# K made two sequences ahead, and two heads to 32 output rows of the product with V

## The chip, the cores and the metric

One NeuronCore of a Trainium2 chip runs the whole program. The metric is the device time of one execution in microseconds (us). The engines are TensorE (PE, with its weight loads shown as PEld), VectorE (DVE), ScalarE (ACT), GpSimd (POOL) and SyncE (SP, which here only issues DMAs).

## What is computed

One decoder layer over 16 sequences of 100 steps and width 256: a selective-scan mixer, then attention to a context of 361 rows per sequence, then a mixture of eight experts, each with a residual and a layer norm. The change lies in the attention:

```python
qh = split_heads(q @ wq + bq)          # 16 heads of depth 16
kh = split_heads(k @ wk + bk)          # k = v = the context, 361 x 256 per sequence
vh = split_heads(v @ wv + bv)
logits = einsum('bhqd,bhkd->bhqk', qh, kh) / sqrt(16) + mask * -1e9
out = einsum('bhqk,bhkd->bhqd', softmax(logits), vh)   # heads merged again
out = out @ wo + bo
```

## The kernel before

`stage_a` (to 483 us) is the mixer, `stage_b` (483 to 918 us) the attention, `stage_c` the experts. The change is in `stage_b`, and at the end of `stage_a` in how `wo` is loaded.

`stage_b` works on one sequence b after the other; `body(seq, s)` is one of them, s its parity, and each engine has its own `body` in a fixed order. `lead` prepares the first sequence and finishes the last four sequences of the mixer (`end`: project, x1T, q); `tail` finishes the last one. A sequence has four steps j of four heads. On PE, step j does, in this order: `times_v` (the product of probabilities and V, called PV below) of the step two back; `scores` of heads 2 and 3; `turn`, which transposes the probabilities of the step before; `scores` of heads 0 and 1 of the next step; and then other work: in step 0 `keys` (half 0 of K for the next sequence) and `spread_inv`, in step 1 `keys` (half 1) and `project`, in step 2 `values` 0 and 1, in step 3 `values` 2, `first_scores` of the next sequence, `turn_x2` and `logits`. `spread_inv` to `logits` belong to the sequence before.

The softmax of a step is shared: DVE adds the mask and takes the row maximum (`mask_and_max`), `finish_step` makes the negative maxima `nmx` and copies two of three transposed blocks to `pT`; ACT makes the exponentials (`exps`), and between the second and the third of them copies the third block (`copy_pT`). `times_v` waits for all three copies.

K goes a long way. ACT copies its high part from PSUM (`copy_k`, half j before the last exponential of step j), DVE makes the low part (`low_k`, in steps 1 and 2), SP stores both parts to DRAM and loads them back in four copies into `k4` (`spread_k`), which `scores` reads. `k4` has two buffers by parity. In `body` SP first waits for V of this sequence, loads the context of the sequence after next and the next q, then does `spread_k` for both halves (each: wait for `low_k`, two stores, wait for them, and, the first time, for all scores of the sequence before, then four loads), then one load of expert weights. POOL multiplies q by a mask per head (`masked_q`).

In `times_v` a head has depth 16, but its matmul takes 32 columns of V from the head's first one and writes 32 output rows. So four heads of a step fill four bands of 32 rows, the upper 16 rows of each band hold what belongs to the next head, and `wo` has zeros in those rows (POOL clears it, `wo_zero`, and four DMAs fill it). `o_ps`, `inv_wide`, `inv_sb` and `oT` are four blocks of 100 columns wide, and `project` takes four products over all 128 rows. The loop of `times_v` goes head by head, three blocks of keys each:

```python
for h in range(HG):
    head = HG * jj + h
    for n, (_, rows) in enumerate(KCH):
        ins = pe.matmul(o_ps[32 * h:32 * h + 32, jj * STEPS:(jj + 1) * STEPS],
                        v[0:rows, s, n, head * HD:head * HD + 32], ...)
```

An fp32 matmul of the program is two MATMUL instructions in the profile.

Of the kernel before, what the change touches and what calls it, by code (L numbers as in the profile page):

```python
# [109 lines left out]
class Shared:  # L110
# [4 lines left out]
    def __init__(self, late, early):  # L115
# [15 lines left out]
        self.wo = view(early, at, HG, D)  # L131
# [150 lines left out]
def stage_a(pr, x1, shared, q_parts, q_stored, bc_rows, ident, xe, xe_cleared, wb_loaded, ctx_loaded):  # L282
# [7 lines left out]
    with ExitStack() as ctx:  # L290
# [35 lines left out]
        x_loaded, wo_zero = sem("x_loaded"), sem("wo_zero")  # L326
# [90 lines left out]
        def _(sp):  # L417
# [56 lines left out]
            sp.wait_ge(wo_zero, 1)  # L474
            for h in range(HG):

                sp.dma_start(shared.wo[32 * h:32 * h + HD],
                             dram["L0_xattn_wo"].rearrange("(j h r) n -> h r j n", h=HG, r=HD)[h]
                             ).then_inc(wb_loaded, 16)
# [5 lines left out]
        def _(pool):  # L485
# [41 lines left out]
            for V in range(UNITS):  # L527
# [393 lines left out]
NUM_WB = 8 + HG  # L921
# [21 lines left out]
def stage_b(pr, x1, shared, q_parts, q_stored, k_parts, ident, lg, w1, w1_loaded, w_loaded, ctx_loaded):  # L943
# [7 lines left out]
    with ExitStack() as ctx:  # L951
# [13 lines left out]
        v = sb("v", [P, 2, len(KCH), D + HD])  # L965
# [40 lines left out]
        ORDER = ["K0", "R", "K1", "proj", "V0", "V1", "V2", "xT", "lg"]  # L1006
        FIRST = ["K0", "K1", "V0", "V1", "V2"]
        LAST = ["R", "proj", "xT", "lg"]
        SHIFT = 2 * len(FIRST) - len(ORDER)

        class Seq:


            def __init__(self, it, s):
                self.it, self.s = it, s

# [3 lines left out]

            def use(self, name):

                b = 2 * self.it + self.s if isinstance(self.it, int) else None
                if b is not None and (b <= 0 or b == SEQS):
                    m = (len(FIRST) * (b + 1) + FIRST.index(name) if b <= 0 else
                         SEQS * len(ORDER) + SHIFT + LAST.index(name))
                    return m, m % 2, m // 2
# [25 lines left out]
        def sequences(eng, lead, body, tail):  # L1053
# [4 lines left out]
            with eng.Fori(1, SEQS // 2) as it:  # L1058
                for s in range(2):
                    body(Seq(it, s), s)  # L1060
            tail(Seq(SEQS // 2, 0))
# [19 lines left out]
        def _(sp):  # L1081
# [8 lines left out]
            def spread_k(seq, s, o):  # L1090

                rows, pairs = slice(o * P, (o + 1) * P), slice(o * P // PAIR, (o + 1) * P // PAIR)
                seq.wait_freed(sp, f"K{o}")
                alone(sp)
                if o == 0:
                    wait(sp, k_loaded[s], half_spreads(seq) - SPREADS)
# [920 lines left out]
```

## Time and profile before

| | |
|---|---|
| median of 3 runs | 1275.28 us (1275.27 to 1281.02) |
| the profiled execution | 1276.47 us, its span 1274.8 us |
| busy over the span | PE 972.5 us (76%), DVE 772.8 (61%), ACT 544.8 (43%), POOL 597.5 (47%) |
| DMA | 127.29 MB, mean 100 GB/s |
| mean granted clock of TensorE | 0.897 of full |

The time has a little around the span. A line such as L1404 is a line of the kernel before. In a timeline, a row is a run of like instructions: start, busy time, engine, line, output and inputs, count, and in brackets how long the engine had been idle and what released it. In busy time by stretch, the columns are the stretch, its length, the busy time (and count) of PE, PEld, DVE, ACT and POOL, PE's granted clock as a share, the share of the DMA engines and GB/s.

### The profile page before, as it was taken

To read this page: it belongs to the slowest core of one execution; us is meant where nothing else is said; L and a number is where in the kernel's file an instruction comes from. 1 tells how busy PE (TensorE), PEld (TensorE's weight loads), DVE (VectorE), ACT (ScalarE), POOL (GpSimd) and SP (SyncE) were. 2 spreads that over 40 slices of the span, in tenths; PEclk is the share of its full clock that TensorE was granted. 3 is DMA by queue.
4 is the path that set the end of the run, shared out by engine and by line. 5 is a ranking of instruction groups with operands and counts; after the bars stand their busy time and mean duration, and the time that the engine had idled before them with its cause. 6 is when DMAs were issued, how large, how long until landed. Compare 5 with 4: busy or idle time off the path is not lost. (4 is left out here: it accounts for less than half of the span.)

```text
span 1274.8 us, 19735 instructions
## 1 busy us (share of the span) xinstructions
PE 972.5 (76%) x5808; PEld 700.9 (55%) x5809; DVE 772.8 (61%) x1522; ACT 544.8 (43%) x1402; POOL 597.5 (47%) x327
## 2 busy tenths in 40 slices
PE   6577678778767777798899899988600999999930
PEld 2232344334333434577777677777400999999920
DVE  3489988989997893576776767776540111111136
ACT  3456437534653542455564545555300322323211
POOL 0578888797889981221231122122047222222146
PEclk9599899889998888899998989998955999999975
DMA  4910310230044003655645645654492011111123
GB/s 117 339 54 30 119 73 2 74 158 1 2 163 131 0 26 83 161 148 140 158 123 144 167 119 140 153 149 122 121 290 78 30 37 37 37 37 33 33 61 106
DMA packets 97404, 127.29 MB, mean 100 GB/s; under 512 B 29012, under 2 KB 88808, under 8 KB 97240
## 3 DMA queue, kind: packets, MB, share of 16 engines
q1 hardware_dynamic: 87336, 115.72, 31.5%
q0 software_dynamic: 4096, 6.57, 1.9%
q10 hardware_dynamic: 5936, 4.57, 1.1%
q8 instruction: 16, 0.26, 0.1%
q14 instruction: 20, 0.16, 0.0%
HBM read 97.33 MB, written 29.49 MB: 99 GB/s over the span
## 5 line engine op out<-in xcount | busy, mean ns | idle before, releaser
L898 PE MATMUL y_ps<-hb,ident 128*128 128x400 f32 x512 | 224.5, 575 | 112.9 <-POOL hb L520 107.2
L512 POOL TENSOR_TENSOR hb<-w,Bs 128x1600 f32<-128x1600 f32 x64 | 230.7, 3606 | 44.7 <-DVE w L798 42.4
L898 PEld LDWEIGHTS y_ps<-hb,ident 128*128 128x128 f32 x512 | 103.0, 214 | 223.4 <-POOL hb L520 144.4
L640 ACT ACTIVATE dA<-w,decay 128x400 f32<-128x400 f32 x256 | 142.0, 587 | 163.2 <-DVE hb L772 110.4
L1195 ACT ACTIVATE prob<-prob,nmx 100x361 f32<-100x361 f32 x256 | 150.7, 590 | 140.1 <-DVE nmx L1277 140.1
L1749 ACT ACTIVATE hT<-hT_ps,b1c 128x128 f32<-128x128 f32 x256 | 69.7, 383 | 223.7 <-PE hT_ps L1932 223.7
L1264 DVE CUSTOM_DVE_ANT_0 prob<-s_ps,early 100x361 f32<-100x361 f32 x256 | 126.1, 529 | 57.6 <-PE s_ps L1404 54.8
L520 POOL TENSOR_TENSOR hb<-hb,Cs 128x800 f32<-128x800 f32 x64 | 129.9, 2029 | 61.3 <-DVE hb L764 61.3
L1156 POOL COPY inv_wide<-inv 100x512 f32<-100x512 f32 x16 | 9.8, 612 | 282.1 <-DVE inv L1285 282.1
L1722 POOL COPY early<-w 128x2048 f32 x32 | 60.6, 1896 | 160.5 <-PE hT_ps L1932 160.5
L1932 PEld LDWEIGHTS hT_ps<-scratch,early 128*128 128x128 f32 x1024 | 121.6, 195 | 3.5 <-issue 1.9
L1932 PE MATMUL hT_ps<-scratch,early 128*128 128x128 f32 x1024 | 122.0, 278 | 1.3 <-DVE scratch L1868 1.3
L764 DVE TENSOR_TENSOR_SCAN dA<-dA,hb 128x800 f32<-128x800 f32 x64 | 116.1, 1815 | 7.6 <-ACT dA L640 7.6
L764 DVE TENSOR_TENSOR_SCAN hb<-dA,hb 128x800 f32<-128x800 f32 x64 | 115.9, 1810 | 5.1 <-POOL hb L512 3.8
L1941 PE MATMUL y_ps_c<-w,hT 128*128 x512 | 115.9, 379 | 0.9 <-DVE y_sb L1884 0.9
L1404 PE MATMUL s_ps<-k,qm 128*100 128x362 f32 x258 | 81.9, 397 | 31.8 <-DMA k<-k_parts 29.9
L1941 PEld LDWEIGHTS y_ps_c<-w,hT 128*128 128x128 f32 x512 | 94.8, 190 | 12.9 <-issue 1.3
L1146 POOL TENSOR_SCALAR qm<-q,early 128x800 fp32r<-128x800 f32 x34 | 77.4, 2287 | 45.4 <-DMA q<-q_parts 40.2
L1431 PE MATMUL o_ps<-pT,v 128*32 128x100 f32 (+1 forms) x1536 | 88.5, 264 | 1.8 <-issue 0.7
L1868 DVE COPY scratch<-x_ps 128x256 f32<-128x256 f32 x33 | 14.0, 425 | 124.8 <-PE x_ps L1920 124.8
L1431 PEld LDWEIGHTS o_ps<-pT,v 128*32 128x32 f32 (+1 forms) x1536 | 73.9, 115 | 15.8 <-issue 13.4
L1417 PE MATMUL t_ps<-ident,prob 100*128 100x100 f32 (+1 forms) x768 | 80.8, 256 | 0.6 <-ACT prob L1195 0.6
(230 smaller groups left out, 1444.8 us busy)
## 6 DMA issues: line engine op xcount, KB each, us to landing
k<-k_parts SPq DMA_DIRECT2D x136, 180.5 KB, 3.6
Bs<-bc_rows SPq DMA_DIRECT2D x16, 800.0 KB, 4.6
Cs<-bc_rows SPq DMA_DIRECT2D x16, 800.0 KB, 6.4
k_parts<-k_sb SPq DMA_DIRECT2D x68, 180.5 KB, 3.4
w<-in_L_ffn_W SPq DMA_DIRECT2D x16, 512.0 KB, 4.8
w<-in_L_ffn_W SPq DMA_DIRECT2D x8, 1024.0 KB, 11.9
q<-q_parts SPq DMA_DIRECT2D x68, 100.0 KB, 3.7
early<-in_ctxT SPq DMA_DIRECT2D x18, 361.0 KB, 5.0
```

Of the source, the lines that this page charges most:

```text
L512: pool.tensor_tensor(hb[:, V % HB_RING:V % HB_RING + 2], du[:, q % 2, half(gp)].unsqueeze(1).to_broadcast(shape), Bs[:, n:n + 2].unsqueeze ...
L520: pool.tensor_tensor(hb[:, V % HB_RING], hb[:, V % HB_RING], Cs[:, n].unsqueeze(1).to_broadcast([P, HALF, QT]), ALU.mult).then_inc(hc_pool, 1)
L640: ins = act.activation(dA[V % 2][:, i * QT:(i + 1) * QT], delta[:, q % 2, g], ACT.Exp, scale=decay[:, g, n:n + 1])
L764: dve.tensor_tensor_scan(h if by_pool(V) else decays, decays, h, 0.0, ALU.mult, ALU.add).then_inc(scan_done, 1)
L898: ins = pe.matmul(y_ps[i][:, 0:QT], ident[:], hb[:, V % HB_RING, i], start=False, stop=(n == STATES - 1))
L1195: ins = act.activation(prob[:, j % 2, h], prob[:, j % 2, h], ACT.Exp, bias=nmx[:, j % 2, h:h + 1], accum_out=rsum[:, s, HG * j + h:HG * j ...
L1264: dve.tensor_tensor_reduce(prob[:, j % 2, h], s_ps[h % 2][0:STEPS, 0:KEYS], mask[:], 1.0, -3.0e38, ALU.add, ALU.max, mx[:, j % 2, h:h + 1] ...
L1404: pe.matmul(s_ps[h % 2][0:STEPS, 0:KEYS_EVEN], qm[:, s, head], k4[:, s, head * HD // PAIR], start=True, stop=True).then_inc(s_full, 1)
L1417: ins = pe.transpose(t_ps[n][0:rows, h * STEPS:(h + 1) * STEPS], prob[:, (j + 1) % 2, h, at:at + rows], ident[0:STEPS, 0:STEPS])
L1431: ins = pe.matmul(o_ps[32 * h:32 * h + 32, jj * STEPS:(jj + 1) * STEPS], v[0:rows, s, n, head * HD:head * HD + 32], pT[0:rows, j % 2, n, h ...
L1932: ins = pe.matmul(hT_ps[s][f // 4][:, (f % 4) * P:(f % 4 + 1) * P], w1_tile[:, s, c, f * P:(f + 1) * P], xTt[:, s, c], start=(c == 0), sto ...
L1941: ins = pe.matmul(y_ps[:, 0:D], hT[:, 1 - s, c], w2[:, bass.ds(e, 1), c, :].rearrange("p a d -> p (a d)"), start=(c == 0), stop=(c == FC - 1))
```

## The change

K of a sequence is made two sequences ahead instead of one. `keys`, `copy_k` and `low_k` move a step later (on PE steps 1 and 2 instead of 0 and 1), use the context that is loaded at the start of the same `body`, and write to `k4[s]`, the buffer of the sequence that is being worked on. On SP, `spread_k` is split: `store_k` for both halves, then a wait for all scores of this sequence, then `load_k` with eight loads; the load of expert weights goes ahead of them. `lead` makes K of sequences 0 and 1, and its parts are in another order. The last bodies make no K, V or q for sequences that don't exist (before, they made them from the first ones). One of V's three products moves from step 2 to step 3.

V gets a block of zeros between the heads of each pair: 16 columns of the even head, 16 zeros, 16 columns of the odd head. A matmul takes 32 of the 48 columns, [even, zeros] or [zeros, odd], and both heads accumulate into the same 32 output rows. A step of four heads then fills two bands of 32 rows, in turn. `o_ps`, `inv_wide`, `inv_sb` and `oT` become half as wide, `project` and `spread_inv` have two products instead of four, `wo` has no zeros and is loaded by one DMA; POOL's memset goes, and SP waits for `delta_ready` itself.

```diff
@@ stage_a, SP
-            sp.wait_ge(wo_zero, 1)
-            for h in range(HG):
-                sp.dma_start(shared.wo[32 * h:32 * h + HD], ...).then_inc(wb_loaded, 16)
+            sp.wait_ge(delta_ready, 2 * QUADS)
+            sp.dma_start(shared.wo, dram["L0_xattn_wo"].rearrange("(c p) n -> p c n", p=P)).then_inc(wb_loaded, 16)
@@ stage_a, POOL
-                if q == QUADS - 1 and at == 1:
-                    pool.wait_ge(delta_ready, 2 * QUADS)
-                    pool.memset(shared.wo, 0.0).then_inc(wo_zero, 1)
@@ stage_b
-        v = sb("v", [P, 2, len(KCH), D + HD])
+        v = sb("v", [P, 2, len(KCH), PAIRS, 3, HD])
-        inv_wide = sb("inv_wide", [STEPS, HEADS, 32])
-        inv_sb = sb("inv_sb", [P, HG * STEPS])
-        oT = sb("oT", [P, HG, STEPS])
+        inv_wide = sb("inv_wide", [STEPS, HEADS, HD])
+        inv_sb = sb("inv_sb", [P, DC * STEPS])
+        oT = sb("oT", [P, DC, STEPS])
-        ORDER = ["K0", "R", "K1", "proj", "V0", "V1", "V2", "xT", "lg"]
+        ORDER = ["R", "K0", "proj", "K1", "V0", "V1", "V2", "xT", "lg"]
@@ stage_b, SP
+            def load_k(s, stored):
+                sp.wait_ge(k_stored, stored)
+                for o in range(DC):
+                    ...
+                    for m, part in enumerate((0, 1, 0, 1)):
+                        sp.dma_start(k4[m * PAIR:(m + 1) * PAIR, s, pairs, 0:KEYS].bitcast(F32), ...)
             def body(seq, s):
-                sp.wait_ge(misc_full, Seq(seq.it, seq.s - 1).use("V2")[0] + 1)
-                load_contexts(sp, dram, shared, ctx_loaded, seq.count(1, 2) % SEQS, s)
-                load_q(seq, seq.count(1, 1) % SEQS)
-                for o in range(DC):
-                    spread_k(seq, 1 - s, o)
+                if seq.makes(2):
+                    sp.wait_ge(misc_full, Seq(seq.it, seq.s - 1).use("V2")[0] + 1)
+                    load_contexts(sp, dram, shared, ctx_loaded, seq.count(1, 2), s)
+                if seq.makes(1):
+                    load_q(seq, seq.count(1, 1))
                 sp.dma_start(w1[:, expert, s], ...)
+                if seq.makes(2):
+                    for o in range(DC):
+                        store_k(seq, s, "", o, seq.it * SPREADS + SPREADS)
+                    alone(sp)
+                    sp.wait_ge(s_full, seq.count(HEADS, HEADS))
+                    alone(sp)
+                    load_k(s, seq.count(STORES, 3 * STORES))
@@ stage_b, ACT
-                    if h == HG - 1 and j < DC:
-                        copy_k(seq, j)
+                    if h == HG - 1 and 1 <= j <= DC and seq.makes(2):
+                        copy_k(seq, "", j - 1, seq.count(STORES, 2 * STORES))
@@ stage_b, DVE
-                seq.free(dve.tensor_tensor(v[0:rows, s, n, 0:D], seq.bank(name)[0:rows, 0:D], bv[0:rows], ALU.add), name)
+                seq.free(dve.tensor_tensor(v[0:rows, s, n, :, 0::2],
+                                           seq.bank(name)[0:rows, 0:D].rearrange("p (m i r) -> p m i r", **heads),
+                                           bv[0:rows].rearrange("p (m i r) -> p m i r", **heads), ALU.add), name)
             def lead(seq):
                 for o in range(DC):
-                    low_k(seq, o)
-                for n in range(len(KCH)):
-                    copy_v(seq, 0, n)
+                    low_k(seq, "", o, DC)
                 for part in range(QS // 2):
                     end.residual(dve, QUADS - 1, range(2 * part, 2 * part + 2))
+                copy_v(seq, 0, 0)
                 end.shifts(dve, QUADS - 1)
+                copy_v(seq, 0, 1)
+                copy_v(seq, 0, 2)
+                for o in range(DC):
+                    low_k(seq, "next ", o, 2 * DC)
             def body(seq, s):
-                    if j in (1, 2):
-                        low_k(seq, j - 1)
+                    if j >= 2 and seq.makes(2):
+                        low_k(seq, "", j - 2, 2 * DC)
@@ stage_b, PE
-                for h in range(HG):
-                    head = HG * jj + h
-                    for n, (_, rows) in enumerate(KCH):
-                        ins = pe.matmul(o_ps[32 * h:32 * h + 32, jj * STEPS:(jj + 1) * STEPS],
-                                        v[0:rows, s, n, head * HD:head * HD + 32],
-                                        pT[0:rows, j % 2, n, h * STEPS:(h + 1) * STEPS],
-                                        start=(n == 0), stop=(n == len(KCH) - 1))
+                c, at = jj // 2, PAIR * 2 * (jj % 2)
+                for n, (_, rows) in enumerate(KCH):
+                    for i in range(2):
+                        for m in range(2):
+                            pair, h = 2 * jj + m, 2 * m + i
+                            ins = pe.matmul(o_ps[at + PAIR * m:at + PAIR * (m + 1), c * STEPS:(c + 1) * STEPS],
+                                            v[0:rows, s, n, pair, i:i + 2].rearrange("p a r -> p (a r)"),
+                                            pT[0:rows, j % 2, n, h * STEPS:(h + 1) * STEPS],
+                                            start=(n == 0 and i == 0), stop=(n == len(KCH) - 1 and i == 1))
-                for j in range(HG):
-                    ins = pe.matmul(bank[0:STEPS, 0:D], oT[:, j], wo[:, j], start=(j == 0), stop=(j == HG - 1))
+                for j in range(DC):
+                    ins = pe.matmul(bank[0:STEPS, 0:D], oT[:, j], wo[:, j], start=(j == 0), stop=(j == DC - 1))
             def lead(seq):
                 for o in range(DC):
-                    keys(seq, 0, o)
+                    keys(seq, 0, "", o, 16)
+                last("proj")
                 for n in range(len(KCH)):
                     values(seq, 0, n)
-                for task in last_tasks: ...
+                for o in range(DC):
+                    keys(seq, 1, "next ", o, 16)
+                last("x1T")
                 first_scores(seq, 0)
+                last("q")
             def body(seq, s):
-                    if j == 0:
-                        keys(seq, 1 - s, 0)
-                        if before:
-                            spread_inv(seq)
-                    if j == 1:
-                        keys(seq, 1 - s, 1)
-                        if before:
-                            project(seq)
-                    if j == 2:
-                        values(seq, 1 - s, 0)
-                        values(seq, 1 - s, 1)
-                    if j == 3:
-                        values(seq, 1 - s, 2)
-                        first_scores(seq, 1 - s)
+                    if j == 0 and before:
+                        spread_inv(seq)
+                    if j in (1, 2) and seq.makes(2):
+                        keys(seq, s, "", j - 1, seq.it * 16 + 32)
+                    if j == 1 and before:
+                        project(seq)
+                    if j == 2 and seq.makes(1):
+                        values(seq, 1 - s, 0)
+                    if j == 3:
+                        if seq.makes(1):
+                            values(seq, 1 - s, 1)
+                            values(seq, 1 - s, 2)
+                            first_scores(seq, 1 - s)
```

## Rows read from the trace of the kernel before

**Rows 1.** Busy time by stretch: us, PE, PEld, DVE, ACT, POOL, clock, DMA, GB/s
```profile
633.00:659.00 26.00, 23.72 (x233) 19.20 (x234) 18.38 (x62) 13.36 (x43) 6.51 (x6) 1.00 0.59 152
...
680.00:686.50 6.50, 5.68 (x39) 4.88 (x40) 2.18 (x9) 0.48 (x3) 2.60 (x3) 0.51 0.64 163
```

**Rows 2.** Waits, summed from 536.85 to 883.31: who waited for whom, us, times, longest
```profile
PE s_ps L1404 <- DMA k<-k_parts: 23.5, 14, 3.1
```

**Rows 3.** Timeline of PE: first score pair of S(0), sequences 1 and 15
```profile
536.85 0.57 PE L1404 MATMUL s_ps<-k,qm 128*100 128x362 f32 x2
...
883.31 0.93 PE L1404 MATMUL s_ps<-k,qm 128*100 128x362 f32 x2
```

**Rows 4.** Timeline of PE through one sequence: start, busy us, instruction, idle before it
```profile
634.53 0.58 PE L1404 MATMUL s_ps<-k,qm 128*100 128x362 f32 x2
...
634.95 1.22 PE L1417 MATMUL t_ps<-ident,prob 100*128 100x100 f32 x12
...
636.43 1.41 PE L1385 MATMUL misc_b<-early 128*128 128x361 f32 x4
...
637.68 1.03 PE L1441 MATMUL misc_b<-ident,inv_wide 100*128 100x100 f32 x8
...
638.64 1.31 PE L1431 MATMUL o_ps<-pT,v 128*32 128x100 f32 x24
...
639.88 0.57 PE L1404 MATMUL s_ps<-k,qm 128*100 128x362 f32 x2
...
643.27 1.97 PE L1450 MATMUL misc_b<-early,oT 128*100 128x256 f32 x8
...
646.41 0.57 PE L1404 MATMUL s_ps<-k,qm 128*100 128x362 f32 x2
...
648.30 1.89 PE L1397 MATMUL misc_b<-early 128*128 128x256 f32 x8
...
651.36 0.57 PE L1404 MATMUL s_ps<-k,qm 128*100 128x362 f32 x2
...
655.39 0.57 PE L1404 MATMUL s_ps<-k,qm 128*100 128x362 f32 x2 [1.53 <-DMA k<-k_parts]
...
658.54 0.58 PE L1404 MATMUL s_ps<-k,qm 128*100 128x362 f32 x2
```

**Rows 5.** Timeline of DVE and ACT in the same sequence
```profile
636.26 0.17 DVE L1277 TENSOR_SCALAR nmx<-mx 100x4 f32<-100x4 f32 x1
...
637.64 0.47 ACT L1186 COPY pT<-t_ps 105x400 f32<-105x400 f32 x1
...
644.43 0.59 DVE L1316 SCALAR_TENSOR_TENSOR k_sb<-misc_b,early,k_sb 128x361 fp32r<-128x361 f32 x1 [0.32 <-ACT k_sb L1178]
...
645.37 0.42 DVE L1296 TENSOR_TENSOR res<-misc_b,x1b 100x256 f32<-100x256 f32 x1 [0.34 <-PE misc_b L1450]
...
646.40 0.18 DVE L1302 BATCH_NORM_AGGREGATE mv_b<-stat_b 100x2 f32<-100x6 f32 x1 [0.15 <-DVE stat_b L1299]
```

**Rows 6.** Timeline of PE in the first sequence
```profile
525.03 1.28 PE L1431 MATMUL o_ps<-pT,v 128*32 128x100 f32 x24 [0.41 <-ACT pT L1186]
...
533.83 0.93 PE L1404 MATMUL s_ps<-k,qm 128*100 128x362 f32 x2 [5.08 <-DMA k<-k_parts]
```

**Rows 7.** Timeline of the DMA issues on SP in the sequence of rows 4
```profile
639.88 0.82 SPq L1098 DMA_DIRECT2D k_parts<-k_sb  x2
...
642.93 1.74 SPq L1104 DMA_DIRECT2D k<-k_parts  x4
...
649.70 1.75 SPq L1104 DMA_DIRECT2D k<-k_parts  x4
```

**Rows 8.** Busy time by stretch, for its last column, the DMA's GB/s
```profile
498.00:502.00 4.00, 0.95 (x6) 0.98 (x7) 0.20 (x2) 2.58 (x7) 0.00 (x0) 0.66 0.77 178
...
578.00:584.00 6.00, 2.78 (x21) 2.06 (x19) 2.71 (x9) 2.81 (x9) 0.00 (x0) 1.00 1.02 259
```

**Rows 9.** Timeline of POOL in the stage before
```profile
396.21 0.95 POOL L536 MEMSET early<- 128x1024 f32 x1
```

More of the change, by code:

```diff
@@ L130, in __init__ @@
         self.tmp = view(early, at, G, QT)
-        self.wo = view(early, at, HG, D)
+        self.wo = view(early, at, DC, D)
         sizes = (DC * D, DC * D, 2 * DC * KEYS, D, D, KEYS, DC * EXPERTS, DC, PAIR // HD)
@@ L1015, in __init__, with makes @@
                 self.it, self.s = it, s
+                self.b = 2 * it + s if isinstance(it, int) else None
             def count(self, per_seq, more=0):
                 return self.it * (2 * per_seq) + (self.s * per_seq + more)
+            def makes(self, ahead):
+                return self.b is None or self.b + ahead < SEQS
             def use(self, name):
[L1023 to L1026, printed above, removed]
+                b = self.b
+                if b is not None and (b <= 0 or b >= SEQS - 2):
+                    if b < 0:
+                        m = LEAD.index(name)
+                    elif b == 0:
+                        m = len(LEAD) + FIRST.index(name)
+                    else:
+                        k = b - (SEQS - 2)
+                        m = (SHIFT + len(ORDER) * (SEQS - 2) + sum(len(names) for names in LAST[:k])
+                             + LAST[k].index(name))
                     return m, m % 2, m // 2
@@ L1057, in sequences @@
                 body(Seq(0, s), s)
-            with eng.Fori(1, SEQS // 2) as it:
+            with eng.Fori(1, SEQS // 2 - 1) as it:
                 for s in range(2):
                     body(Seq(it, s), s)
+            for s in range(2):
+                body(Seq(SEQS // 2 - 1, s), s)
             tail(Seq(SEQS // 2, 0))
@@ L1155, in after @@
                 alone(pool)
-                pool.tensor_copy(inv_wide[:], inv[:].unsqueeze(2).to_broadcast([STEPS, HEADS, 32])).then_inc(wide_ready, 1)
+                pool.tensor_copy(inv_wide[:], inv[:].unsqueeze(2).to_broadcast([STEPS, HEADS, HD])).then_inc(wide_ready, 1)
                 wait(pool, mv_ready, seq.count(1, -1))
@@ L1353, in body @@
                     if j == 3:
-                        copy_v(seq, 1 - s, 2)
+                        if seq.makes(1):
+                            copy_v(seq, 1 - s, 1)
+                            copy_v(seq, 1 - s, 2)
                         if before:
@@ L1475, in lead, with last @@
             def lead(seq):
+                def last(name):
+                    for task in last_tasks:
+                        if task[0] == name:
+                            uses.acquire(pe, task)
+                            ins = {"proj": end.project, "x1T": end.turn_x1, "q": end.queries}[name](pe, *task[1:])
+                            ins.then_inc(last_full, 1)
                 for o in range(DC):
-                    keys(seq, 0, o)
+                    keys(seq, 0, "", o, 16)
+                last("proj")
                 for n in range(len(KCH)):
                     values(seq, 0, n)
-                for task in last_tasks:
-                    uses.acquire(pe, task)
-                    ins = {"proj": end.project, "x1T": end.turn_x1, "q": end.queries}[task[0]](pe, *task[1:])
-                    ins.then_inc(last_full, 1)
+                for o in range(DC):
+                    keys(seq, 1, "next ", o, 16)
+                last("x1T")
                 first_scores(seq, 0)
+                last("q")
                 for o in range(DC):
```

88 lines of the change are left out of this document (42 added, 46 removed).

## The prediction

> **What bounds the kernel now.** I read the busy time by stage, then the waits, then the timeline of one sequence. The change works in the attention stage (483 to 918 us of a span of 1274.8); before it there is one POOL memset, behind it nothing. In that stage TensorE (PE) is busy most of the time, 23.72 of 26 us in a stretch at full granted clock [rows 1], and its one large wait is for K's transfer: 23.5 us in 14 sequences, 1.68 each [rows 2]. So the stage runs at PE's pace plus that wait. In the timeline the reader should see that PE takes its work in a fixed order, four steps a sequence [rows 4].
>
> I call S(j) the start of the score pair (heads 2 and 3) of step j. In the sequence shown, S(0) to S(3) are 634.53, 639.88, 646.41 and 651.36 and the next S(0) is 658.54: steps of 5.35, 6.53, 4.95 and 7.18, together 24.01 us [rows 4]. The mean of 14 sequences, from the S(0) at 536.85 to that at 883.31, is 346.46 / 14 = 24.75 [rows 3]. The 0.74 between them is longer waits and stretches at half clock: where a wait was long, PE ran on at a granted 0.51 (1.2 GHz) [rows 1].
>
> **Step 0.** The K product leaves it (it ran from 636.43 to 637.68, 1.25), and spread_inv goes from 8 PE instructions to 4, half of 638.64 - 637.68 = 0.96, so 0.48. PE, done with scores and transposes at S(0) + 1.90, would be at the product with V (PV) at + 2.4 [rows 4]. But this PV reads the copy of the transposed probabilities that ScalarE (ACT) makes between its exponentials: it ends at 637.64 + 0.47, which is S(0) + 3.58, because the row maxima (nmx) only stand at 636.26 and two exponentials go ahead [rows 5]. PE was late enough so far. In the first sequence, where it has less to do, it did wait for just this copy, 0.41 us [rows 6]. With 0.15 (estimate) from copy to PV and 1.24 from PV to the next scores (638.64 to 639.88), S(1) = S(0) + 4.97. Of 1.73 us taken from PE, 1.35 come back as a new wait: **5.35 becomes 4.97**.
>
> **Step 1.** K's first half is made here, as its second half is now. Project goes from 8 instructions to 4, half of the 1.97 us busy [rows 4], 0.98; oT, which it waits for, is half as wide, 0.08 (estimate). **6.53 becomes 5.47.** VectorE (DVE) must keep up: low_k can't start before ACT's copy of K (644.43, S(1) + 4.55) and takes 0.59; the residual's three instructions behind it last from 645.37 to 646.40 + 0.18, 1.21 us [rows 5]. They now end at S(1) + 6.3, some 0.35 later (estimate) than the score maxima of step 2 want DVE. So nmx of step 2 is 0.35 late; PE's own work in that step covers it.
>
> **Step 2.** It gets K's second half (1.41 busy) and loses four of its eight V products (half of 1.89) [rows 4]: **4.95 becomes 5.42.**
>
> **Step 3.** It gets those four V products, 0.94, and loses the wait for K, 1.53 [rows 4]: K is now loaded a sequence ahead. **7.18 becomes 6.59.** The wait for x2T stays. Sum: **22.45 us**, against 24.01.
>
> **PV itself.** It stays 24 PE instructions a step, but over two bands of 32 output rows in turn, where it was four bands one after the other. No row shows that order. Now 24 take 1.24 us start to start, while 12 full-width transposes with as many columns are busy 1.22, about 0.085 each without the tail of the last [rows 4]; 24 in single file would be 24 x 0.085 + 0.2 = 2.24. So two run at a time, not four, with four bands. Lower bound 1.2 (two bands always beside each other), upper 2.24 (single file). I take 1.24: two at a time need only two bands.
>
> The Trainium skill, "TensorEngine Tiling (Array Packing)", sections "Tiling Modes" and "Theoretical Speedup", gives four independent tiles at 128x32 and up to 4x. By that rule four bands would run four at a time and two bands half as fast, which speaks against this change; the trace does not agree, with 1.24 us where single file would be 2.24. By the rule the change would cost what the first rival below gives.
>
> **The waits that move on SP.** SP waits, in order, for the stores of K's second half, then for all scores of the sequence, and issues eight K loads in a row. Behind that stand the context load for the *same* sequence's K product (it used to come a whole sequence early), the four q loads and W1. The second low_k ends like the first, 5.14 after its S, and 0.35 later: near S(3) + 0.1. From store to load takes 3.05 (639.88 to 642.93), so the loads start at about S(3) + 3.4, and issuing them takes 8 x 0.44 = 3.5 [rows 7]. Four loads (722 KB) now release PE 5.69 us after their first issue (649.70 to 655.39) [rows 4, 7]. The other four and the context are 1083 KB more: at 259 GB/s 4.2 us, at 178 GB/s 6.1 [rows 8]. The context would be there 9.9 to 11.8 after the first issue, S(3) + 13.3 to 15.2. PE wants it for K at 6.59 + 4.97 + 1.90 = S(3) + 13.46. So the bounds of this new wait are 0 and 1.8 us a sequence; I take 0.35, near the lower end: the faster rate is from a stretch that moves K together with a context, as here, the slower from K alone. The q loads land behind it; POOL's masks of q then end in step 2, and the next sequence's first scores come ten microseconds later, so they hide. **22.8 us a sequence.**
>
> **Small ones.** copy_v writes with a stride; no row has that. Its bounds are nothing and the 0.6 of low_k [rows 5] on DVE in step 3, where V is needed a step later: 0. The inv copy, oT and inv_wide become narrower, off PE's path: 0. The memset of wo (0.95 us) leaves POOL, which went into it without idle time [rows 9]: between 0 and -0.95, taken 0, as DVE and POOL take turns there. SP waits for delta instead of the memset: 0, what follows is needed much later.
>
> **Lead.** Two K are made instead of one, and values and K go between the last quad's steps. The first sequence's wait of 5.08 for K [rows 6] goes; against it, the context for the third K is loaded only behind eight new K loads and q's store, so PE may wait for that in its place. Bounds -9 (the whole wait and an earlier start) and 0; taken -5.
>
> **Last sequences.** The fourteenth interval makes no K: step 2 then runs at ACT's pace, 4.97 + 0.35 = 5.3, no wait for a context, 22.3. The last sequence has these steps too: 4.97 + 5.47 + 5.3 = 15.7 against 16.83 [rows 4], -1.1; behind it spread_inv (-0.48) and project (-0.98) lie on the path: -2.6.
>
> **Sum against the profiled execution's own 1276.47:** lead -5, 13 sequences x (22.8 - 24.75) = -25.4, the fourteenth -2.4, the last -2.6: -35.4, so 1241.1. That run lies 1.2 over the median of 1275.28, within the runs' spread; I forecast **1241**. Own range: 22.3 to 23.8 a sequence and lead +-4 give 1230 to 1258.
>
> **Rivals.**
> *PV in single file (slower).* If bands exclude each other in the new order, or go in parallel only over many bands, each PV takes 2.24 instead of 1.24, on PE's path: 64 PVs, +64, 1305. It decides from 1.24 + 35/64 = 1.8 us a PV on. For it: bands go from four to two. Against it: two at a time is what is seen already. 0.06.
> *Context late.* The wait before K is the upper bound, and PE drops to half clock in some sequences, as it does now after its longest waits [rows 1]: +2 a sequence, +28, 1269. For it: eight loads in a row at the slower rate. 0.12.
> *ACT's copy no bound.* If it comes earlier, step 0 is PE's 1.90 + 0.48 + 1.24 = 3.62, and with the context in time -1.7 a sequence: 1217. Against it: nmx hangs on scores that PE gives at S(0). 0.08.
> *K's wait stays,* 1.68 a sequence: 1264. The load would have to take over 20 us from S(3) on. 0.02.
>
> **Chances.** Forecast 0.72. A range that leaves out 2 in 10 runs from 1218 to 1262. What a measurement of this kernel can tell from no change is about 0.5%, 6.4 us. Faster by more: 0.72 + 0.08 + 0.02 + half of the late context: 0.88. Same 0.06 (the other half), slower 0.06.
>
> **What would show it.** Right: no wait of the scores on K's transfer; a wait of PV on ACT's copy of about 1.2 us once a sequence; project and spread_inv with 4 instructions; S(0) to S(0) near 22.8, clock near 1.0; PV in 1.2 to 1.3 us. Wrong: a wait of the K product on the context over 1 us; PV over 1.8 us; DVE without idle time, which would mean that it has become the bound.

## The result, and the profile after

The changed kernel takes 1238.58 us (median of 4 runs, 1235.28 to 1240.41), against 1276.57 for the kernel before, measured beside it (1275.27 to 1281.02): a ratio of 0.968, interval 0.965 to 0.971. That is 38.0 us faster; 1241 was forecast. The profiled execution took 1238.37 us with a span of 1236.7, 38.1 less than before.

The account goes by the mark of the prediction, the S(0) of each sequence. The rows below are the S(0) of sequences 1 and 15 (timeline of PE), those that answer to [rows 3].

```profile
535.44 0.58 PE L1425 MATMUL s_ps<-k,qm 128*100 128x362 f32 x2
...
848.45 0.58 PE L1425 MATMUL s_ps<-k,qm 128*100 128x362 f32 x2
```

So 14 sequences take 313.01 us, 22.36 each, where it was 346.46 and 24.75. By the same timelines, before and after:

| part of the span | forecast | measured |
|---|---|---|
| first K product of the stage (483.85, now 483.21) | 0 | -0.6 |
| from there to S(0) of sequence 1 (the lead) | -5 | -0.8 |
| 13 sequences that make K (24.75 each, now 22.48) | -25.4 | -29.5 |
| the fourteenth, which makes none (now 20.82) | -2.4 | -3.9 |
| the last, to the start of `stage_c` (35.02, now 32.93) | -2.6 | -2.1 |
| `stage_c`, which is not touched | 0 | -1.2 |
| sum | -35.4 | -38.1 |

The two rows of the 14 sequences take the kernel before at its mean of 24.75, as the forecast did. Its own first 13 took 24.59 and its fourteenth 26.74, against which the two rows are -27.5 and -5.9; their sum is the same.

The waits of PE over the same 14 sequences: who waited for whom, us, times, longest.

```profile
PE o_ps L1454 <- ACT pT L1202: 17.4, 15, 1.2
PE misc_b L1410 <- DMA early<-in_ctxT: 9.0, 13, 2.0
PE misc_b L1488 <- DVE x2T_b L1333: 6.4, 14, 0.5
```

The wait of the scores on K, 23.5 us [rows 2], is gone from the list. In its place stand two: PV waits for ACT's copy once a sequence, and the K product waits for its context, 9.0 / 13 = 0.69 each. The timeline of PE in a steady sequence shows where they lie (start, busy us, instruction, idle time before it); it answers to [rows 4].

```profile
695.37 0.58 PE L1425 MATMUL s_ps<-k,qm 128*100 128x362 f32 x2
695.78 1.22 PE L1438 MATMUL t_ps<-ident,prob 100*128 100x100 f32 x12
696.78 0.65 PE L1425 MATMUL s_ps<-k,qm 128*100 128x362 f32 x2
697.27 0.62 PE L1464 MATMUL misc_b<-ident,inv_wide 100*128 100x100 f32 x4
699.09 1.23 PE L1454 MATMUL o_ps<-pT,v 128*32 128x100 f32 x24 [1.20 <-ACT pT L1202]
700.25 0.58 PE L1425 MATMUL s_ps<-k,qm 128*100 128x362 f32 x2
...
702.71 1.48 PE L1410 MATMUL misc_b<-early 128*128 128x361 f32 x4 [0.40 <-DMA early<-in_ctxT]
704.02 1.02 PE L1473 MATMUL misc_b<-early,oT 128*100 128x256 f32 x4
...
706.14 0.58 PE L1425 MATMUL s_ps<-k,qm 128*100 128x362 f32 x2
...
711.37 0.58 PE L1425 MATMUL s_ps<-k,qm 128*100 128x362 f32 x2
...
712.84 1.92 PE L1418 MATMUL misc_b<-early 128*128 128x256 f32 x8
714.41 0.69 PE L1425 MATMUL s_ps<-k,qm 128*100 128x362 f32 x2
...
717.33 0.58 PE L1425 MATMUL s_ps<-k,qm 128*100 128x362 f32 x2
```

S(0) to S(0) is 21.96 us, in steps of 4.88, 5.89, 5.23 and 5.96. PE has no work for 1.20 us in step 0 and for 0.40 in step 1. `spread_inv` and `project` have four instructions each. From the start of PV to the next scores it is 1.16.

The mean of 22.36 holds one sequence of 25.23. Two stretches by busy time (the steady sequence and that one; columns as in [rows 1]):

```profile
695.37:717.33 21.96, 19.90 (x196) 16.19 (x195) 17.25 (x57) 13.12 (x42) 5.92 (x5) 1.00 0.65 158
604.00:629.23 25.23, 21.52 (x196) 17.17 (x195) 17.32 (x57) 13.13 (x42) 5.92 (x5) 0.93 0.58 140
```

In the second, the K product waited 2.05 us for its context, and the granted clock then fell to 0.5 (1.2 GHz) for 3.4 us: the mean is 0.93. Over all 14 sequences the mean granted clock is 0.99, where it was 0.96.

In the lead, the wait for K of 5.08 us [rows 6] is gone, but another came:

```profile
520.09 2.77 PE L1410 MATMUL misc_b<-early 128*128 128x361 f32 x4 [6.83 <-DMA early<-in_ctxT]
522.80 2.21 PE L1454 MATMUL o_ps<-pT,v 128*32 128x100 f32 x24
```

PE waits 6.83 us for the context of the third sequence, and its clock is at 0.5 from 508.4 to 525.4, so a PV that takes 1.23 has 2.21 here. The half clock began 4.9 us ahead of this wait, behind shorter waits of PE on DVE (1.90 and 0.40 us); the wait lies inside it. Wait and half clock together are why the lead gained only 0.8.

### The profile page after: what moved, and what is told of

Its sections match the earlier page's. It is cut to its first block and busy times, and to the rows that moved or that the text cites. A ratio compares the mean times of both kernels' runs of the same rounds, so it can differ in the third digit from the quotient of the medians.

```text
span 1236.7 us, 19156 instructions
## 1 busy us (share of the span) xinstructions
PE 932.8 (75%) x5658; PEld 671.5 (54%) x5659; DVE 767.8 (62%) x1517; ACT 541.9 (44%) x1400; POOL 588.6 (48%) x324
## 3 DMA queue, kind: packets, MB, share of 16 engines
q0 software_dynamic: 4096, 6.57, 1.9%
## 5 line engine op out<-in xcount | busy, mean ns | idle before, releaser
L1161 POOL TENSOR_SCALAR qm<-q,early 128x800 fp32r<-128x800 f32 x32 | 72.7, 2284 | 157.5 <-DMA q<-q_parts 137.3
L1454 PE MATMUL o_ps<-pT,v 128*32 128x100 f32 (+1 forms) x1536 | 81.2, 258 | 21.2 <-ACT pT L1202 20.1
L1454 PEld LDWEIGHTS o_ps<-pT,v 128*32 128x32 f32 (+1 forms) x1536 | 67.5, 113 | 36.3 <-DVE pT L1293 23.0
L1438 PEld LDWEIGHTS t_ps<-ident,prob 100*128 100x128 f32 (+1 forms) x768 | 77.9, 154 | 4.2 <-ACT prob L1211 2.4
```

Source lines behind the costliest of these rows:

```text
L1438: ins = pe.transpose(t_ps[n][0:rows, h * STEPS:(h + 1) * STEPS], prob[:, (j + 1) % 2, h, at:at + rows], ident[0:STEPS, 0:STEPS])
L1454: ins = pe.matmul(o_ps[at + PAIR * m:at + PAIR * (m + 1), c * STEPS:(c + 1) * STEPS], v[0:rows, s, n, pair, i:i + 2].rearrange("p a r -> p ...
```

## The experiments

Two theories stood at the start. **Theory 1**, the prediction's: the gain is K's wait; the pairs make PE's work shorter and pay only once K isn't late; what is late next is the context. **The rival**: the two parts are worth about the same whether alone or together. Times are medians. The kernel before took 1279.74, 1292.03 and 1273.6 us beside the three groups of runs, so ratios of different groups are not set against each other. Differences to the changed kernel's 1238.58 carry that spread between groups in the first two; beside the third it was run again and took 1239.16. Where a difference is small, the sequence (mean of 14, S(0) to S(0)) is given too. It comes from one profile a kernel, and two profiles of the changed kernel gave 313.01 and 317.17 us for the 14, so differences below some 4 us there, 0.3 a sequence, show nothing by themselves.

### The pairs alone

The kernel before with only the part of the diff that concerns PV (`v`, `wo`, `o_ps`, `inv_wide`, `inv_sb`, `oT`, `times_v`, `project`, `spread_inv`):

```diff
-                for h in range(HG):
-                    head = HG * jj + h
-                    for n, (_, rows) in enumerate(KCH):
+                c, at = jj // 2, PAIR * 2 * (jj % 2)
+                for n, (_, rows) in enumerate(KCH):
+                    for i in range(2):
+                        for m in range(2):
...
```

> The kernel before with the pairs of heads alone; K is still made one sequence ahead. Theory 1: K's way from low_k over DRAM back to the scores sets when the next sequence can start, and it hangs on steps that PE's savings behind them don't move; what PE saves in step 1 and later (project 0.98, three PVs at 0.08) is then waited for at K. The wait of the scores on K's transfer grows from 1.68 to about 2.7 us a sequence, and only what is saved in step 0 (spread_inv 0.48, one PV) is gained: some 0.5 us a sequence, 14 x 0.5 + 2 at the end and in the memset, about 1267. Rival, additive: each PE microsecond saved is gained, 0.48 + 0.98 + 4 x 0.08 = 1.8 a sequence, -27, 1250, and the wait for K stays at 1.7.

Measured: 1292.08 us against 1279.74, ratio 1.010 (1.007 to 1.012). **Slower**, by 1.0%, which is little but clear of the runs' spread; a sequence is 25.90 in place of 24.75. Its waits, places of its timeline, and the busy time of the 14 sequences:

```profile
PE s_ps L1400 <- DMA k<-k_parts: 40.0, 14, 4.8
```

```profile
636.44 0.58 PE L1400 MATMUL s_ps<-k,qm 128*100 128x362 f32 x2 [2.55 <-DMA k<-k_parts]
...
638.42 2.22 PE L1429 MATMUL o_ps<-pT,v 128*32 128x100 f32 x24
640.57 0.93 PE L1400 MATMUL s_ps<-k,qm 128*100 128x362 f32 x2
...
643.93 1.62 PE L1381 MATMUL misc_b<-early 128*128 128x361 f32 x4
...
645.91 1.23 PE L1429 MATMUL o_ps<-pT,v 128*32 128x100 f32 x24
```

```profile
534.44:896.99 362.55, 313.82 (x2719) 251.77 (x2717) 240.68 (x799) 183.04 (x588) 79.92 (x58) 0.90 0.55 137
```

The wait for K grew from 1.68 to 40.0 / 14 = 2.86, close to what theory 1 said: K comes when it comes, and a faster PE waits longer. What neither theory had is the second price. Behind the wait of 2.55 PE runs at half clock, so that PV is busy 2.22 where it takes 1.23 a few microseconds later; the mean clock of the 14 sequences is 0.90. PE's busy time is 313.8 us, as before (313.4), although it has 8 instructions a sequence fewer: the half clock took back all that the pairs saved. It also lies where it delays the next K. In the rows above, the scores that waited start at 636.44 and the first product of the next K at 643.93, 7.5 us later. Over the 14 sequences that stretch takes 6.7 us on average, 5.5 in the kernel before. From there to the next scores that wait for K it takes 19.0, where it was 19.2. So what PE saves in that second part is lost at the wait, and what the half clock adds to the first part makes the sequence longer.

### K two sequences ahead alone

The changed kernel with the old PV, its zeros in `wo`, the memset and four-block `project` and `spread_inv`. The edit is the diff without the lines that concern PV; `times_v` is again

```diff
+                for h in range(HG):
+                    head = HG * jj + h
+                    for n, (_, rows) in enumerate(KCH):
+                        ins = pe.matmul(o_ps[32 * h:32 * h + 32, jj * STEPS:(jj + 1) * STEPS], ...)
```

> The changed kernel with the old product with V: four bands, wo with zeros, project and spread_inv with 8 instructions; K is made two sequences ahead. Theory 1: no wait of the scores on K; the sequence is the changed kernel's 22.4 plus project's 0.98 and about 0.24 for three PVs, while spread_inv's longer time is hidden in step 0 by the wait of PV for ACT's copy, which shrinks from 1.2 to about 0.7: 23.6 us, 14 x (23.6 - 24.75) = -16, about 1260. Rival, additive: the whole wait and the half clock go without any new wait, 1.68 + 0.74 = 2.4 a sequence, -34, 1242.

Measured: 1259.83 us, ratio 0.983 (0.980 to 0.986), a sequence 23.67. Its largest waits:

```profile
PE o_ps L1456 <- ACT pT L1209: 12.0, 17, 1.0
PE misc_b L1414 <- DMA early<-in_ctxT: 9.0, 11, 2.2
```

Theory 1 holds within a microsecond. Each against the kernel before of its own group, the parts alone are worth +12 and -20, together -38: the pairs are a loss while K is late and a gain of about 20 when it is not (1.31 a sequence, 18.4 us, by the timelines).

### The two bands one after the other

Both versions of PV have the same 24 instructions. In the changed kernel the loop over the two bands was put outermost:

```diff
-                for n, (_, rows) in enumerate(KCH):
-                    for i in range(2):
-                        for m in range(2):
+                for m in range(2):
+                    for n, (_, rows) in enumerate(KCH):
+                        for i in range(2):
```

> The changed kernel with the loop over the two bands outermost: all 12 PE instructions of one band, then all of the other. Theory 1: in one band one instruction starts every 0.085 us, and another band only starts when the first has two or three left (so it was with four bands); then a PV takes about 10 x 0.085 + 12 x 0.085 + 0.2 = 2.0 instead of 1.16 us start to start, 64 x 0.85 = +54 against the changed kernel, about 1293, slower than before. Rival: the order within a step doesn't matter, the number of bands alone does: 1.16 as now, about 1239.

Measured: 1272.93 us, ratio 0.994 (0.992 to 0.996), a sequence 24.54. One PV and what follows it:

```profile
691.59 1.91 PE L1454 MATMUL o_ps<-pT,v 128*32 128x100 f32 x24 [1.21 <-ACT pT L1202]
693.43 0.58 PE L1425 MATMUL s_ps<-k,qm 128*100 128x362 f32 x2
```

PV takes 1.84 to the next scores, in place of 1.16. So the order of the instructions matters, as theory 1 said, but less than it said (1.84, not 2.0). The first rival of the prediction, PV in single file, is near in this order, 1.84 of its 2.24 us, and past the 1.8 from which it was to decide: most of the gain of the change would have been used up.

### Four bands in turn

The kernel before with the two loops of `times_v` exchanged, and nothing else:

```diff
-                for h in range(HG):
-                    head = HG * jj + h
-                    for n, (_, rows) in enumerate(KCH):
+                for n, (_, rows) in enumerate(KCH):
+                    for h in range(HG):
+                        head = HG * jj + h
```

> The kernel before with its four bands taken in turn (the loop over the heads innermost) instead of one after the other. Theory 1: two bands run at a time, whatever the order, so 24 instructions of a PV still take 1.1 to 1.24 us start to start. Rival, four independent bands: each band has 6 instructions, 6 x 0.085 + 0.2 = 0.7 us. The time as a whole stays within 0.5% of before in either case, as the wait for K takes up what PE saves; the row of a PV decides.

Measured, in one run: 1281.06 us, beside 1279.74 (1276.82 to 1283.23), a sequence 24.88. A PV, its first four instructions alone, and the waits of the 14 sequences:

```profile
696.53 0.72 PE L1431 MATMUL o_ps<-pT,v 128*32 128x100 f32 x24
697.18 0.57 PE L1404 MATMUL s_ps<-k,qm 128*100 128x362 f32 x2
```

```profile
696.53 0.29 PE L1431 MATMUL o_ps<-pT,v 128*32 128x100 f32 x4
```

```profile
PE s_ps L1404 <- DMA k<-k_parts: 37.5, 14, 4.1
```

**Theory 1 fell here.** PV takes 0.65 to the next scores, where the old order takes 1.24; the first four instructions, one for each band, are done within 0.29 us, where one alone has 0.27. Four bands do run at once; the old order, band by band, lets about two of them meet. The one time lies within the spread of the kernel before, since K is late: its wait grew to 37.5 / 14 = 2.68 and the mean clock of the 14 sequences fell to 0.91.

### The context of the third sequence in the lead

```diff
+                    if s == 0:
+                        sp.wait_ge(misc_full, Seq(0, -1).use("V2")[0] + 1)
+                        load_contexts(sp, dram, shared, ctx_loaded, 2, 0)
...
-                    load_contexts(sp, dram, shared, ctx_loaded, seq.count(1, 2), s)
+                    if not first(seq):
+                        load_contexts(sp, dram, shared, ctx_loaded, seq.count(1, 2), s)
```

> The changed kernel, with the context of the third sequence loaded in the lead, behind the first eight K loads, instead of in the first sequence. Theory 1: the first sequence's K product waits 6.83 us for this context, and the half clock from 508 to 525 us follows from it; both go, and nothing else is late there: -5 to -7, about 1232. Rival: another transfer takes its place (the q of the second sequence and POOL's masks of it come behind the same DMAs): under -2.

Measured: 1233.82 us (1238.58 for the changed kernel). The lead's wait is gone, but the next sequence's K product now waits in its place:

```profile
534.26 2.77 PE L1414 MATMUL misc_b<-early 128*128 128x361 f32 x4 [3.17 <-DMA early<-in_ctxT]
```

The sequence around it takes 27.23 us, with half clock, and one two later takes 25.84. By the marks the lead gained 8.4 us (11.2, of which 2.8 are an earlier start of the stage), and the 14 sequences gave 5.4 of them back, little more than the 4.2 by which two profiles of the changed kernel differ. Of the lead's half clock 6.8 us stayed (505.6 to 512.4; it was 17 us in the changed kernel), so theory 1 was wrong that all of it follows from this wait.

### Every context a sequence early

The same, and each later context is loaded behind the stores of K and ahead of the eight K loads, a whole sequence before its K product:

```diff
-                if seq.makes(2):
-                    sp.wait_ge(misc_full, Seq(seq.it, seq.s - 1).use("V2")[0] + 1)
-                    load_contexts(sp, dram, shared, ctx_loaded, seq.count(1, 2), s)
...
+                    if seq.makes(3):
+                        sp.wait_ge(misc_full, seq.use("V2")[0] + 1)
+                        load_contexts(sp, dram, shared, ctx_loaded, seq.count(1, 3) % SEQS, 1 - s)
                     alone(sp)
```

> As ctx_lead, and in every sequence the next context is loaded ahead of the eight K loads, not behind them. Theory 1: K's product no longer waits for a context (9.0 us in 13 sequences of the changed kernel), so the gain is that of ctx_lead and up to 9 more, about 1224. Rival: behind that wait DVE is late with residual and row maxima, so PE waits there instead and only the lead's gain is left, about 1231.

Measured: 1225.4 us, as theory 1 said. S(0) of sequences 1 and 15:

```profile
526.85 0.58 PE L1428 MATMUL s_ps<-k,qm 128*100 128x362 f32 x2
...
834.42 0.58 PE L1428 MATMUL s_ps<-k,qm 128*100 128x362 f32 x2
```

Its first K product starts at 483.20, as in the changed kernel (483.21), so the lead is shorter by 535.44 - 526.85 = 8.6 us, and the 14 sequences by 313.01 - 307.57 = 5.4. The wait of the K product on its context has left the list, and there is no half clock in the 14 sequences. The context behind eight K loads was thus the whole of what the lead failed to gain.

### ACT's copy ahead of the exponentials

```diff
+                if with_copy:
+                    copy_pT(seq, j)
                 act.wait_ge(nmx_ready, seq.count(SPS, j + 1))
                 for h in range(HG):
-                    if h == HG // 2 and with_copy:
-                        copy_pT(seq, j)
```

> The changed kernel, with ACT's copy of the third transposed block ahead of the four exponentials instead of between the second and the third. Theory 1: PV no longer waits for it in step 0 (20.1 us in 16 sequences), but K's product in step 1 then comes earlier and waits for the context, whose time is set by the K loads ahead of it: the wait on the context grows by what the other loses, under 3 us gained, 1236 to 1239. Rival: the 1.25 us a sequence are gained, -17, about 1221.

Measured: 1237.45 us. Its waits:

```profile
PE misc_b L1410 <- DMA early<-in_ctxT: 16.6, 13, 2.4
PE o_ps L1454 <- DVE pT L1293: 6.8, 14, 0.5
```

PV now waits 0.5 in place of 1.2, for DVE's copies; the K product waits 16.6 in place of 9.0. The wait moved, as theory 1 said, and the time stayed: 1.1 us is within the spread.

With each context early as well:

> ScalarE copies its third of the transposed probabilities ahead of the first exponential, and each context is loaded a sequence early, both over the changed kernel. Alone, the copy brought 1.1 us and the contexts about 13. Theory 1 (the copy sets PE's pace in step 0 as soon as the context is in time): step 0 falls from 4.87 to about 4.2, the others stay as with the early contexts (5.4, 5.5, 5.96), 21.1 a sequence: about 1215. Rival (the exponentials, now 0.47 later, delay the transposes of the next step and take it back): about 1225, as with the early contexts alone.

Measured: 1209.33 us, a sequence 21.12 against 21.97 with the early contexts alone. The same edit that was worth 1.1 us, or nothing, while the context was late is worth 14 * 0.85 = 11.9 in the sequences alone when it is not. The copy's place did bound step 0, and the exponentials behind it did not take it back:

```profile
672.57 0.57 PE L1428 MATMUL s_ps<-k,qm 128*100 128x362 f32 x2
...
675.60 1.23 PE L1457 MATMUL o_ps<-pT,v 128*32 128x100 f32 x24 [0.51 <-DVE pT L1296]
676.76 0.57 PE L1428 MATMUL s_ps<-k,qm 128*100 128x362 f32 x2
```

Step 0 is 4.19 us.

### Are the pairs needed? K ahead with four bands in turn

K two sequences ahead alone, and the two loops of `times_v` exchanged as above; no pairs.

> K two sequences ahead, the old product with V (wo with zeros, project and spread_inv with 8 instructions), and its four bands in turn. four_in_turn showed a PV of 0.48 us from first to last start in that order, against 0.98 for two bands in turn and 1.06 for four one after the other. Theory 1: a sequence is that of k_only, 23.67, less 0.58 for the two PVs of steps 2 and 3 behind the K product each, while what the other two save is waited for at the context: 22.5, about 1241, no better than the changed kernel. Rival: all four count, 23.67 - 2.3 = 21.4, about 1227.

Measured: 1261.1 us (1256.2 to 1266.8). Both theories missed; PV is at 0.65, yet the kernel is no faster than with the old order (1259.83; a sequence takes 24.03 here and 23.67 there). Its waits, and the K product of a steady sequence:

```profile
PE misc_b L1414 <- DMA early<-in_ctxT: 27.8, 13, 3.8
```

```profile
694.04 1.48 PE L1414 MATMUL misc_b<-early 128*128 128x361 f32 x4 [1.69 <-DMA early<-in_ctxT]
```

The wait for the context is three times that of K ahead alone, and the mean clock of the sequences is 0.95. It is the same story a third time. If so, early contexts must set it free:

> K two sequences ahead with the old product with V, its four bands in turn, and each context loaded a sequence early: no pairs of heads at all. Without the early contexts this took 1261.1, with 2.1 us of wait for the context in each sequence. Theory 1 (that wait was all that held it back): its steps are 4.4, 5.9, 5.0 and 5.9, together 21.1 a sequence, about 1215, which is under the 1225.4 of the pairs with early contexts. Rival (the pairs are needed for the gain): above 1232.

Measured: 1214.83 us, a sequence 21.30, and no wait for the context. So the pairs are not needed for the gain; two bands in turn cost 1.16 us a PV where four cost 0.65, and the halves of `project` and `spread_inv` that the pairs save are worth less than that (21.97 a sequence with pairs, 21.30 without, both with early contexts). K ahead with the old order and early contexts was not run, so what the order alone is worth there is open.

With ACT's copy ahead too:

> The kernel before it in this list, and ScalarE's copy ahead of the exponentials. Theory 1: step 0 falls to about 3.7, the sequence to 20.4, about 1204. Rival (DVE's maxima and ScalarE's exponentials become the bound of a step, near 5.2 us): no better than without the moved copy, about 1215.

Measured: 1206.36 us, a sequence 20.56 (20.4 was expected). The waits and the busy time of its 14 sequences:

```profile
PE misc_b L1493 <- DVE x2T_b L1340: 6.4, 14, 0.5
PE t_ps L1445 <- ACT prob L1221: 4.9, 15, 0.4
```

```profile
528.74:816.64 287.90, 271.61 (x2821) 210.94 (x2820) 248.11 (x799) 185.98 (x586) 82.38 (x56) 1.00 0.72 171
```

No transfer is waited for, and PE is busy 271.6 of 287.9 us at full clock. It is the fastest kernel here, 32 us under the changed one. Against the pairs with the same edits (1209.33) it gains 3.0 by the medians and 14 * 0.56 = 7.8 by the sequences; in the profiled executions the stage before ended 7.3 us later in this one (first K product at 487.64, there 480.36). The two differ in that stage by the memset and the loads of `wo`, but kernels without them lie 6.5 us apart there too (480.36 to 486.84). How much of the difference is the four bands therefore stays open; that they are not slower does not.

Beside these three ran the changed kernel once more:

> The changed kernel, unedited, on the chip of this batch, so that the three others can be set against it: a ratio to the kernel before near 0.968, as measured for it. Every theory expects this.

Measured: 1239.16 us, ratio 0.972 (0.968 to 0.975). Its profile splits the time in another way than the first: the lead is 2.3 us shorter and the 14 sequences 4.2 longer (317.17, 22.65 each). PE waits for the context 9 times there, 10.8 us in all, where it was 13 times and 9.0.

## Why the prediction was right, point by point

**What bounds it.** Right: PE's order of work plus the wait for K. The experiments add that the wait was worth more than its 1.68 us, since half clock follows it: with the wait gone the mean clock of the sequences was 0.99 (0.96 before), with a longer wait, in the pairs alone, 0.90.

**Step 0** was 4.97 and came to 4.88. PV started at S(0) + 3.72 (3.58 + 0.15 = 3.73 in the forecast), held by ACT's copy:

```profile
698.48 0.47 ACT L1202 COPY pT<-t_ps 105x400 f32<-105x400 f32 x1
```

The new wait is 1.20 us, as asked for under "what would show it". `all_early` confirms that this copy was the bound: moved ahead, the step went to 4.19.

**Step 1** was 5.47, and 5.82 with the wait for the context; it came to 5.89, with 0.40 of wait. **Step 2** was 5.42 and came to 5.23.

**Step 3** was 6.59 and came to 5.96: the largest miss inside the sequence shown. I added four V products as 0.94 us of busy time, but the 1.03 of the four that were there already held the tail of their last one; eight run from 712.84 to 714.41, 1.57, so the four cost 0.54. Another 0.27 lies between the logits product, which reads x2T, and PV. The first three rows are of the kernel before, the last two of the changed one:

```profile
652.83 1.03 PE L1397 MATMUL misc_b<-early 128*105 128x256 f32 x4
...
656.59 0.52 PE L1465 MATMUL misc_b<-early,x2T_b 128*100 128x8 f32 x4 [0.46 <-DVE x2T_b L1312]
657.30 1.30 PE L1431 MATMUL o_ps<-pT,v 128*32 128x100 f32 x24 [0.19 <-issue]
```

```profile
715.73 0.52 PE L1488 MATMUL misc_b<-early,x2T_b 128*100 128x8 f32 x4 [0.46 <-DVE x2T_b L1333]
716.17 1.23 PE L1454 MATMUL o_ps<-pT,v 128*32 128x100 f32 x24
```

The 0.19 of "issue" is missing in this sequence, but about every second one of the changed kernel takes as much longer there (693.55 to 694.22 in the one before): its step 3 is 5.96 or 6.17 by turns, and 6.05 on average. In these rows a busy time has one tail a group, and two groups that became one lost one of them.

**All 13 sequences.** The steps average 4.87, 6.31, 5.25 and 6.05 us; forecast were 4.97, 5.82 with the wait, 5.42 and 6.59. So step 1 was longer by 0.49, with more wait and some half clock, and step 3 shorter by 0.54, and the two nearly made up for each other. In the second profile of the changed kernel step 1 averages 6.57 and the sequence 22.80, the forecast's own figure, by the same compensation.

**PV.** The value held (1.24 forecast, 1.16 measured), the reading behind it did not. I took two at a time as what the bands can do. It was what the old order allowed: in turn, four bands gave 0.65. The Trainium skill, "TensorEngine Tiling (Array Packing)", sections "Tiling Modes" and "Theoretical Speedup", has four independent tiles at 128x32; four bands in turn agree with it, and my sentence that the trace did not agree was wrong. An estimate from its four tiles is that two bands run half as fast as four, and 1.16 against 0.65 is nearly that. What saved the forecast is that the kernel before did not use its four bands; that was luck. The rival built on single file was well placed too: with the two bands one after the other, PV went to 1.84.

**The context's wait** was 0.35, bounds 0 and 1.8; it was 0.69 on average, and 0.40 in the steady sequence. The chain on SP came as written:

```profile
714.65 3.65 SPq L1110 DMA_DIRECT2D k<-k_parts  x8
718.57 0.41 SPq L919 DMA_DIRECT2D early<-in_ctxT  x1
```

The K loads start at S(3) + 3.28 (3.4 forecast) and take 3.65 to issue (3.5). The context released PE 13.5 us after the S(3) of the sequence before (689.20 to 702.71), near the early end of the forecast's 13.3 to 15.2. PE was ready for it after 13.1 us, not 13.46, above all since step 3 was shorter. The rival "context late" with half clock happened in one sequence, the 25.23 above, and in the lead; the edit that loads contexts early was worth 13.2 us.

**The lead** is the term that was mis-sized: -5 forecast, -0.8 measured, within its bounds of -9 and 0. The forecast named the wait that took the place of K's, for the context of the third sequence, and gave it half of the gain. It took nearly all: 6.83 us, more than the 5.08 removed. In all, 20.4 us of the lead were at half clock; in the kernel before it was 17.1, and with every context a sequence early 10.3. Without that wait the lead came to a little more than the upper end of the forecast: 8.6 us less than in the changed kernel, so -9.4 in all.

**Small ones.** The strided `copy_v` takes 0.42 us on DVE, where the plain write took 0.41 in the sequence of [rows 4]; taken 0, it was 0.01. The memset gave -0.64 at the start of the stage, inside its bounds; the profiled executions differ there by up to 6.5 us between kernels with the same code, so this is no measurement of it. The last sequence came to -2.1 for -2.6, but not as worked out: to its S(3) it gained 2.6 where 1.1 was forecast (14.85 us for 17.46), and behind that it lost 0.5 where 1.5 was to be gained, since its last PVs ran at half clock (3.53 us for two of them, 2.12 before). `stage_c`'s -1.2 was not in the forecast, and nothing in the change explains it; all profiles with pairs have 355.1 to 355.9 us there and all with four bands 356.0 to 357.0.

So the mechanism was right, and the sum came out so close partly by luck: the lead gained 4.2 less than forecast and the 14 sequences 5.6 more, by step 3 and by the fourteenth (20.82, 22.3 forecast). By the second profile it is 1.9 less and 1.5 more.

## What to carry to other kernels

Taking work from an engine that waits for a transfer buys nothing, and costs when the longer wait lowers its clock; the pairs and the earlier copy were worth +12 and about 0 us with their input late, and about -20 and -12 with it in time, so first make every input early, the one queued behind it and the lead's included. A product in column bands should go through the bands in turn in program order, since bands that stand far apart in that order do not meet. When the trace shows a unit at some rate, ask whether the unit or the order of its instructions sets it, and say so before a rule is called contradicted.

## What the runs showed of the hardware

The same 24 instructions with 32 output columns each, over 128 or 105 rows, take 1.84 us to the next scores over two bands one after the other, 1.24 over four one after the other, 1.16 over two in turn, and 0.65 over four in turn. Within one band the starts lie mostly 0.085 us apart, in every one of these orders. Weight loads and products of bands that share all rows overlap, for as many bands at a time as stand close together in the program.

Waits of 2 to 3 us of PE were followed by a stretch at half clock in the rows shown (2.05 us of wait, then 3.4 us at 0.5, in the sequence of 25.23; 2.55 in the pairs alone), so that a wait cost more than its length. The length alone does not decide it: in the run with ACT's copy moved alone, a wait of 1.52 us was followed by one (723.0 to 726.4) and a wait of 2.38, up to 543.16, was not. What decides, the runs do not settle.
